# Attention of layer 1 in one pass over eight tiles, two heads' 8-bit probabilities in one transposing DMA

## The chip, the cores and the metric

One core of a Trainium2 chip (trn2) runs the whole program. The metric is the device time of one execution in microseconds; the median of three runs stands for a kernel. A trace of one execution, with the duration of each instruction, lies beside the times.

## The reference, cut to what matters

The program is a stack of four layers over `x` (16 x 64 tokens, 256 wide, so 1024 rows), each of a cross attention and a feed-forward part, with a layer norm ahead of each and a residual behind it. The change touches layer 1's attention alone:

```python
q = (x @ Wq + bq).reshape(1, B * N, H, hd)          # H = 16 heads of hd = 16
kv = (cond @ Wkv + bkv).reshape(1, -1, 2, H, hd)
q = _fq_sym(q * scale, axis=-1)                     # 8-bit steps: round(q / s) * s, s = max|q| / 127
k = _fq_sym(k, axis=-1); v = _fq_sym(v, axis=2)
attn = softmax(einsum('bhqd,bhkd->bhqk', q, k))
attn = _fq_unsigned(attn, axis=-1)                  # round(attn / s) * s, s = max(attn) / 255
out = einsum('bhqk,bhkd->bhqd', attn, v)
x = x + out.reshape(B, N, C) @ Wp + bp
```

All 1024 queries attend to all 1024 keys, in each of 16 heads. The quantised probabilities are the integers 0 to 255.

## The kernel before, in words

The 1024 queries are eight tiles of 128 rows. `attention1` (L778) is called twice, once for each half of four tiles; each call is a block of its own with a barrier behind it, and `program` (L2159) closes the semaphores after both. Keys, values and weights are in SBUF by then: `m.kT` (the keys transposed, three bf16 parts of 16 rows in 64 rows a head, two heads to 128 partitions), `m.v1`, `m.w1q`, `m.w1p`.

The head of a call: the layer norm of the four tiles (L88 to L104), their transposes on TensorE (L107), copies of them to `xT` by ScalarE (L958) and VectorE (L1030), the output bias added into `x` (L1033), the query projection of all four tiles (L918 to L923), the bias of the queries (L985) and the quantising of tile 0 (L988 to L1001), whose rounding is written three times into `q_int` (L1000). TensorE turns `q_int` (L890), and ScalarE copies it to `qT` (L945).

Then come 64 units, one for each tile and head. TensorE writes the scores of a unit, 128 x 1024, into one of three pairs of PSUM banks (L875). VectorE takes the maximum of each row (L1007). GpSimd makes the bias of the exp of it, minus maximum times scale plus ln 255 (L860). ScalarE takes the exp of the scores with that bias and writes int16 (L965); it rounds, so the value is the 8-bit probability, and the sum of the row is accumulated beside it. VectorE casts the integers to bf16, two units behind (`BACK`, L1013). SyncE's queue transposes 128 x 1024 bf16 in SBUF with a DMA into `aT` (L850), six buffers (`NA`). TensorE multiplies them with the values six units behind the scores (`LAG`, L885), eight products of 16 columns, into its columns of bank 6.

Every engine works through a list in a fixed order, with waits on semaphores. The work of the tiles beside the units has places in that list, by head number (L836): VectorE scales the output of the tile before at head 5 (L1015), quantises the next queries at head 8, and adds the projected output to `x` at head 11 (L1024). TensorE turns the output at head 7 (L905), projects it at head 9 (L912; it waits for ScalarE's copy at L953, which stands in ScalarE's list behind the exp of head 7), and turns the next queries at head 12 (L896); ScalarE copies these at head 13. At the end of each half the last tile's values, scaling, turning, projection and addition are alone. A product of fp32 operands is two matmul instructions in the trace.

Of the kernel before, what the change touches and what calls it, by code (L numbers as in the profile page):

```python
# [13 lines left out]
BF16 = mybir.dt.bfloat16  # L14
# [55 lines left out]
class Norm:  # L70
# [17 lines left out]
    def vector(self, nc, dve, x):  # L88
        for j in range(HT):
            nc.vector.bn_stats(self.stats[:, j, :], x[:, j, :]).then_inc(self.s_stats, 1)  # L90
        dve.wait_ge(self.s_stats, HT)
        for j in range(HT):
            nc.vector.bn_aggr(self.moments[:, j, :], self.stats[:, j, :]).then_inc(self.s_moments, 1)  # L93
        dve.wait_ge(self.s_std, 1)
        nc.vector.reciprocal(self.rstd[:, :], self.std[:, :]).then_inc(self.s_rstd, 1)
        dve.wait_ge(self.s_rstd, 1)
        for j in range(HT):
            nc.vector.tensor_scalar(self.xn[:, j, :], x[:, j, :], self.moments[:, j, 0:1],  # L98
                                    self.rstd[:, j:j + 1], ALU.subtract, ALU.mult).then_inc(self.s_xn, 1)
# [678 lines left out]
def attention1(nc, sems, m, bank, half):  # L778

# [3 lines left out]
    NA = 6  # L786
    BACK = 2
    with ExitStack() as ctx:
        def sb(name, shape, dt=F32):
            return ctx.enter_context(nc.sbuf_tensor(f"{name}_{half}", shape, dt))  # L790

        norm = Norm(nc, ctx, sems, f"a1_{half}")
        xT = sb("a1_xT", [P, KD, HTOK])
        qf = sb("a1_qf", [P, HT, D])
        q_max = sb("a1_qmax", [P, HT, H1])
        q_scale = sb("a1_qscale", [P, HT, H1])
        q_neg = sb("a1_qneg", [P, HT, H1])
        q_inv = sb("a1_qinv", [P, HT, H1])
        q_int = sb("a1_qint", [P, HT, H1, QROWS], BF16)
        qT = sb("a1_qT", [P, H1 // 2, HTOK], BF16)  # L800
        top = sb("a1_top", [P, NA])
        bias = sb("a1_bias", [P, NA])
        a_int = sb("a1_probs_int", [P, NA, T], I16)
        den = sb("a1_den", [P, HT, H1])
        inv = sb("a1_inv", [P, HT, H1])
        a = sb("a1_probs", [P, NA, T], BF16)
        aT = sb("a1_probsT", [P, NA, NT, P], BF16)
        o = qf
        oT = xT

        s_xT = sems("a1_xT_psum")
        s_xT_sb = sems("a1_xT_sbuf")
        s_q = sems("a1_q_psum")
        s_qb = sems("a1_q_biased")
        s_chain = sems("a1_chain")
        s_zero = sems("a1_q_zeroed")
        s_qi = sems("a1_q_int")
# [6 lines left out]
        s_a = sems("a1_probs")  # L824
        s_aT = [sems(f"a1_probsT{i}") for i in range(NA)]
# [7 lines left out]
        units = [(h, j) for j in range(HT) for h in range(H1)]  # L833
        NU = len(units)

        SCALE_OUT, NEXT_Q, TURN_OUT, PROJECT, ADD, TURN_Q = 5, 8, 7, 9, 11, 12  # L836

        def scores_at(u):

            return (u + 1) % NS  # L840

        with nc.Block() as block:
            @block.sync
            def _(sp):

                for u in range(NU):
                    sp.wait_ge(s_a, u + 1)
                    if u >= NA:
                        sp.wait_ge(s_o, u - NA + 1)
                    sp.dma_start_transpose(aT[:, u % NA, :, :], a[:, u % NA, :]).then_inc(s_aT[u % NA], 16)  # L850

            @block.gpsimd
            def _(pool):
                nc.gpsimd.memset(q_int[:, :, :, 3 * N1:QROWS], 0.0).then_inc(s_zero, 1)

                for u, (h, j) in enumerate(units):
                    pool.wait_ge(s_top, u + 1)
                    if u >= NA:
                        pool.wait_ge(s_exp, u - NA + 1)
                    nc.gpsimd.tensor_scalar(bias[:, u % NA:u % NA + 1], top[:, u % NA:u % NA + 1], q_neg[:, j, h:h + 1], LN255,  # L860
                                            ALU.mult, ALU.add).then_inc(s_bias, 1)

            @block.tensor
            def _(pe):
                def scores(u):
                    h, j = units[u]
                    rows = slice(h % 2 * QROWS, h % 2 * QROWS + 3 * N1)
                    if h == 0:
                        pe.wait_ge(s_qT_sb, j + 1)
                    if u == 2:  # L870
                        pe.wait_ge(s_qb, HT)
                    if u >= NS:
                        pe.wait_ge(s_exp, u - NS + 1)
                    for c in range(2):
                        mm = nc.tensor.matmul(bank[2 * scores_at(u) + c][:, :], qT[rows, h // 2, j * P:(j + 1) * P],  # L875
# [3 lines left out]
                def values(u):  # L879
                    h, j = units[u]  # L880
                    pe.wait_ge(s_aT[u % NA], 16 * (u // NA + 1))
                    if h == 0 and j:
                        pe.wait_ge(s_on, j)
                    for c in range(NT):
                        mm = nc.tensor.matmul(bank[6][:, h * N1:(h + 1) * N1],  # L885
                                              aT[:, u % NA, c, :], m.v1[:, c, h * N1:(h + 1) * N1],
                                              start=(c == 0), stop=(c == NT - 1))
                    mm.then_inc(s_o, 1)

                def turn_q(j):  # L890

                    pe.wait_ge(s_qi, j + 1)
                    if j >= 2:
                        pe.wait_ge(s_x, j - 1)
                    for p in range(H1 // 2):
                        mm = nc.tensor.transpose(bank[7][:, :].bitcast(BF16)[:, p * P:(p + 1) * P],  # L896
                                                 q_int[:, j, 2 * p:2 * p + 2, :].rearrange("p h r -> p (h r)"), m.identb[:, :])
                    mm.then_inc(s_qT, 1)

                def turn_out(j):  # L900

                    pe.wait_ge(s_on, j + 1)
# [24 lines left out]
                for u in range(NU + LAG):
                    j, h = u // H1, u % H1
# [1286 lines left out]
```

## Time and profile before

| | us |
|---|---|
| median of 3 runs | 1238.0 |
| lowest and highest | 1236.8, 1239.74 |
| the profiled execution, its own time | 1239.74 |
| its span, first to last instruction | 1237.9 |
| TensorE busy | 915.5 (74%) |
| VectorE busy | 815.4 (66%) |
| ScalarE busy | 522.4 (42%) |
| GpSimd busy | 68.8 (6%) |

The mean granted clock of TensorE was 0.749. TensorE's busy time counts pipelined matmuls from start to modelled end, so a high share does not say that it is at its peak, while one of VectorE does say much. Engine shares are means over many stages with different limits; the attention of layer 1 lies between 213 and 485 us of the span, and it is read alone.

### The profile page before, as it was taken

The page shows a single profiled execution, that of the slowest core. Times are in us where ns is not written, and L with a number is a line of the kernel's source. Part 1 is how long each engine was busy: PE and PEld are TensorE (multiplying, and loading weights), DVE is VectorE, ACT ScalarE, POOL GpSimd, SP SyncE. Part 2 cuts the span into 40 slices and gives each one's busy share as a digit, 9 for nine tenths or more (in the row PEclk, how much of TensorE's full clock was granted, in tenths as well). Part 3 has the DMA queues.
Part 4 walks back from the last instruction along what each step waited for, and adds up shares of the span by engine and source line. Part 5 has one row for each costly group of instructions (what it writes and reads, how often), then busy time and mean ns, then how long its engine had stood idle before and what let it go on. Part 6 is the DMA issues. An engine that isn't in the chain of part 4 may idle for free. (4 is left out here: it accounts for less than half of the span.)

```text
span 1237.9 us, 15644 instructions
## 1 busy us (share of the span) xinstructions
PE 915.5 (74%) x5735; PEld 601.8 (49%) x5735; DVE 815.4 (66%) x1398; ACT 522.4 (42%) x764; POOL 68.8 (6%) x169
## 2 busy tenths in 40 slices
PE   5357865688858884737447999928981899699997
PEld 3246632233232331424336888704540454578886
DVE  5896555899859986676755444465626571477876
ACT  2665323578737773323313443323332244233332
POOL 0000000122202220000000000020002000000000
PEclk9567667655565555767657999958995799589999
DMA  9240000388918884000000000080007100111101
GB/s 326 111 106 1 2 1 1 65 154 151 162 30 156 154 154 69 1 1 1 1 0 1 1 1 1 1 145 11 1 1 131 25 1 1 52 39 52 52 26 35
DMA packets 174252, 68.72 MB, mean 56 GB/s; under 512 B 143072, under 2 KB 169824, under 8 KB 174176
## 3 DMA queue, kind: packets, MB, share of 16 engines
q1 hardware_dynamic: 173760, 67.58, 26.1%
q8 instruction: 46, 0.75, 0.2%
q10 hardware_dynamic: 416, 0.13, 0.1%
q14 instruction: 30, 0.25, 0.1%
HBM read 26.67 MB, written 7.41 MB: 28 GB/s over the span
## 5 line engine op out<-in xcount | busy, mean ns | idle before, releaser
L965 ACT ACTIVATE a_probs_int<-banks,a_bias,a_qscale 128x1024 int16<-128x1024 f32 x128 | 154.0, 1204 | 48.3 <-POOL a_bias L860 48.3
L1007 DVE TENSOR_REDUCE a_top<-banks 128x1 f32<-128x1024 f32 x128 | 155.4, 1216 | 12.6 <-PE banks L875 12.6
L875 PE MATMUL banks<-kT,a_qT 48*128 48x512 bf16 x256 | 127.9, 606 | 29.4 <-ACT a_probs_int L965 16.4
L1722 PE MATMUL banks<-a_e,a_values 128*72 128x256 f32 x512 | 126.9, 392 | 2.2 <-ACT a_out L1764 1.7
L1775 ACT ACTIVATE a_e<-banks 128x1024 f32<-128x1024 f32 x64 | 65.3, 1023 | 127.7 <-PE banks L1701 127.7
L1824 DVE TENSOR_REDUCE a_negtop<-banks 128x4 bf16<-128x1024 f32 x64 | 76.1, 1218 | 55.6 <-PE banks L1690 55.2
L885 PEld LDWEIGHTS banks<-v,a_probsT 128*128 128x128 bf16 x1024 | 37.4, 106 | 114.1 <-DMA a_probsT<-a_probs 67.3
L1722 PEld LDWEIGHTS banks<-a_e,a_values 128*72 128x72 f32 x512 | 69.5, 145 | 45.6 <-issue 16.6
L1690 PE MATMUL banks<-a_kop,a_qop 48*128 48x256 bf16 x256 | 31.1, 336 | 54.0 <-DMA a_qop<-q_parts_dram 43.9
L885 PE MATMUL banks<-v,a_probsT 128*128 128x16 bf16 x1024 | 49.0, 177 | 15.3 <-DMA a_probsT<-a_probs 15.0
L1538 DVE TENSOR_TENSOR f_hidden<-f_gelu,banks 128x512 f32<-128x512 f32 x32 | 22.0, 688 | 55.4 <-ACT f_gelu L1508 55.4
L860 POOL TENSOR_SCALAR a_bias<-a_top,a_qneg 128x1 f32<-128x1 f32 x128 | 46.9, 367 | 200.2 <-DVE a_top L1007 189.8
L1799 DVE RECIPROCAL a_inv<-a_out 8x512 f32<-8x512 f32 x8 | 26.8, 3344 | 46.8 <-ACT a_out L1764 46.7
L2056 DVE SCALAR_TENSOR_TENSOR x<-banks,f_comb,x 128x256 f32<-128x256 f32 x128 | 55.5, 476 | 0.2 <-PE banks L1950 0.2
L1925 PE MATMUL banks<-f_xT_high,f_w_high 128*128 128x512 f32 x136 | 54.7, 402 | 0.4 <-ACT f_score L1972 0.4
L1013 DVE CAST a_probs<-a_probs_int 128x1024 bf16<-128x1024 int16 x128 | 53.2, 415 | 2.1 <-ACT a_probs_int L965 2.1
L1925 PE MATMUL banks<-f_xT_low,f_w_high 128*128 128x512 f32 x136 | 54.4, 400 | 0.0
L1925 PE MATMUL banks<-f_xT_high,f_w_low 128*128 128x512 f32 x136 | 53.9, 396 | 0.0
L1462 PE MATMUL banks<-f_xT_high,f_w_high 128*128 128x512 f32 x128 | 51.4, 401 | 1.2 <-DVE f_xT_low L1531 1.2
L1462 PE MATMUL banks<-f_xT_low,f_w_high 128*128 128x512 f32 x128 | 51.1, 399 | 0.0
L1462 PE MATMUL banks<-f_xT_high,f_w_low 128*128 128x512 f32 x128 | 50.8, 397 | 0.0
L1690 PEld LDWEIGHTS banks<-a_kop,a_qop 48*128 48x128 bf16 x256 | 9.4, 103 | 79.3 <-issue 59.0
(298 smaller groups left out, 1917.5 us busy)
## 6 DMA issues: line engine op xcount, KB each, us to landing
f_w_raw<-in_L_ffn_experts_gate_up SPq DMA_DIRECT2D x16, 256.0 KB, 2.7
k_parts_dram<-c_parts SPq DMA_DIRECT2D x1, 3072.0 KB, 9.3
a_kop<-k_parts_dram SPq DMA_DIRECT2D x4, 768.0 KB, 10.9
w2T<-in_L_ffn_w_gating SPq DMA_DIRECT2D x2, 1024.0 KB, 10.0
a_probsT<-a_probs SPq DMA_TRANSPOSE x128, 3.4
f_w_raw<-in_L_ffn_experts_down SPq DMA_DIRECT2D x16, 128.0 KB, 2.6
q_parts_dram<-a_parts SPq DMA_DIRECT2D x4, 384.0 KB, 4.9
a_qop<-q_parts_dram SPq DMA_DIRECT2D x8, 192.0 KB, 3.5
```

The source lines that it names most:

```text
L860: nc.gpsimd.tensor_scalar(bias[:, u % NA:u % NA + 1], top[:, u % NA:u % NA + 1], q_neg[:, j, h:h + 1], LN255, ALU.mult, ALU.add).then_inc( ...
L875: mm = nc.tensor.matmul(bank[2 * scores_at(u) + c][:, :], qT[rows, h // 2, j * P:(j + 1) * P], m.kT[rows, h // 2, c * 512:(c + 1) * 512], ...
L885: mm = nc.tensor.matmul(bank[6][:, h * N1:(h + 1) * N1], aT[:, u % NA, c, :], m.v1[:, c, h * N1:(h + 1) * N1], start=(c == 0), stop=(c == ...
L965: nc.scalar.activation(a_int[:, u % NA, :], m.two_banks[scores_at(u)][:, :], ACT.Exp, bias=bias[:, u % NA:u % NA + 1], scale=q_scale[:, j, ...
L1007: nc.vector.tensor_reduce(top[:, u % NA:u % NA + 1], m.two_banks[scores_at(u)][:, :], X, ALU.max).then_inc(s_top, 1)
L1013: nc.vector.tensor_copy(a[:, u % NA, :], a_int[:, u % NA, :]).then_inc(s_a, 1)
L1462: mm = nc.tensor.matmul(bank[2 * gu + n % 2][:, :], left, right, start=(i == 0), stop=(i == len(ops) - 1))
L1722: mm = nc.tensor.matmul(bank[6][0:VC, s * D:(s + 1) * D], values_of[:, j % 2, c, s, h * VC:(h + 1) * VC], e[:, u % NE, e_, c, :], start=(h ...
L1775: nc.scalar.activation(e[:, u % NE, :, :, :].rearrange("p e c n -> p (e c n)"), m.two_banks[place["exp", u]][:, :], ACT.Exp, scale=N3 ** - ...
L1824: nc.vector.tensor_reduce(neg[:, u, :], m.two_banks[n % NB][:, :].rearrange("p (i n) -> p i n", n=D), X, ALU.max, negate=True).then_inc(s_ ...
L1925: mm = nc.tensor.matmul(bank[2 * gu + n % 2][:, :], left, right, start=(i == 0), stop=(i == len(ops) - 1))
L2056: ins = nc.vector.scalar_tensor_tensor(m.x_all[:, t, :], out, comb[:, t, expert - 1:expert], m.x_all[:, t, :], ALU.mult, ALU.add)
```

## The change

`attention1` is called once, for all eight tiles, 128 units. In it:

- The exp writes uint8, into every second byte of a 128 x 1024 int16 buffer: the even unit the low bytes, the odd unit the high bytes. One transposing DMA then carries two units (64 instead of 128). VectorE's cast is gone.
- Behind the DMA, GpSimd copies each unit's bytes, two apart, to bf16 in `aT` (three pairs of buffers). The values run ten units behind the scores, not six.
- The bias of the exp is made by VectorE, right behind the maximum and after a wait for it, not by GpSimd.
- The queries are made tile by tile inside the loop, a tile ahead: normalising (VectorE, head 0), turning x (TensorE, head 1), its copy (ScalarE, behind exp 1), projection (TensorE, head 3), quantising (VectorE, head 5), the two repeats and the scale by GpSimd (behind its unit 2), turning q (TensorE, behind the scores of head 13), its copy (ScalarE, behind exp 13). Turned queries take a place in the ring of the three score buffers.
- Both biases, of the queries and of the output, are a third product of the projection (a row of ones times the bias).
- The output of the tile before: scaled at head 10, turned at 12 (its copy behind exp 12), projected at 13 ahead of the turning of q, added at 15.
- The layer norms of both halves stand in the one head; `attention1` and `ffn1` share one set of semaphores.

The diff, cut to its core:

```diff
-def attention1(nc, sems, m, bank, half):
+def attention1(nc, sems, m, bank):
     NS = 3
-    NA = 6
-    BACK = 2
+    NA = 4
+    NV = 3
+    NB = 6
+    LAG = 10
+    NU = NT * H1
+    APPLY, TURN_X, PROJECT_Q, QUANTISE, REPEAT_Q = 0, 1, 3, 5, 2
+    SCALE_OUT, TURN_OUT, PROJECT, TURN_Q, ADD = 10, 12, 13, 13, 15
+    products = [("q", 0)]
+    for u in range(NU):
+        products.append(("s", u))
+        if u % H1 == TURN_Q and u // H1 + 1 < NT:
+            products.append(("q", u // H1 + 1))
...
             def _(sp):
-                for u in range(NU):
-                    sp.wait_ge(s_a, u + 1)
-                    if u >= NA:
-                        sp.wait_ge(s_o, u - NA + 1)
-                    sp.dma_start_transpose(aT[:, u % NA, :, :], a[:, u % NA, :]).then_inc(s_aT[u % NA], 16)
+                for k in range(NU // 2):
+                    sp.wait_ge(s_exp, 2 * k + 2)
+                    if k >= NA:
+                        sp.wait_ge(s_a, 2 * (k - NA) + 2)
+                    sp.dma_start_transpose(twoT[:, k % NA, :, :], two[:, k % NA, :]).then_inc(s_twoT[k % NA], 16)
...
             def _(pool):
+                def repeat_q(n):
+                    pool.wait_ge(s_qr, n + 1)
+                    nc.gpsimd.tensor_scalar(q_scale[:, n, :], q_scale4[:, n, :], 0.25, 1.0, ALU.mult, ALU.mult).then_inc(s_qs, 1)
+                    for i in range(1, 3):
+                        nc.gpsimd.tensor_copy(q_int[:, n % 2, :, i * N1:(i + 1) * N1], q_int[:, n % 2, :, 0:N1]).then_inc(s_qi, 1)
...
+                for u in range(NU):
+                    pool.wait_ge(s_twoT[k % NA], 16 * (k // NA + 1))
+                    if k >= NV:
+                        pool.wait_ge(s_o, u - 2 * NV + 1)
+                    nc.gpsimd.tensor_copy(aT[:, k % NV, e_, :, :].rearrange("p c q -> p (c q)"),
+                                          twoT[:, k % NA, :, :].rearrange("p c q -> p (c q)").bitcast(U8)
+                                          .rearrange("p (n two) -> p n two", two=2)[:, :, e_]).then_inc(s_a, 1)
...
+                def project_q(n):
+                    pe.wait_ge(s_xT_sb, n + 1)
+                    nc.tensor.matmul(right, m.ones[0:1, :], m.bq1[0:1, :], start=True, stop=False)
+                    for k in range(KD):
+                        mm = nc.tensor.matmul(right, xT[:, n % 2, k, :], m.w1q[:, k, :], start=False, stop=(k == KD - 1))
+                    mm.then_inc(s_q, 1)
...
+                for n, (kind, i) in enumerate(products):
+                    if kind == "q":
+                        turn_q(n, i)
+                    else:
+                        scores(n, i)
+                        if i >= LAG:
+                            values(i - LAG)
+                        j, h = i // H1, i % H1
+                        if h == TURN_X and j + 1 < NT:
+                            turn_x(j + 1)
+                        if h == PROJECT_Q and j + 1 < NT:
+                            project_q(j + 1)
                         if h == TURN_OUT and j:
                             turn_out(j - 1)
                         if h == PROJECT and j:
                             project(j - 1)
...
             def _(act):
-                    nc.scalar.activation(a_int[:, u % NA, :], m.two_banks[scores_at(u)][:, :], ACT.Exp, bias=bias[:, u % NA:u % NA + 1],
+                    nc.scalar.activation(two[:, k % NA, :].bitcast(U8).rearrange("p (n two) -> p n two", two=2)[:, :, u % 2],
+                                         m.two_banks[place["s", u]][:, :], ACT.Exp, bias=bias[:, u % NB:u % NB + 1],
                                          scale=q_scale[:, j, h:h + 1], accum_out=den[:, j, h:h + 1]).then_inc(s_exp, 1)
+                    if h == TURN_X and j + 1 < NT:
+                        x_copy(j + 1)
                     if h == TURN_OUT and j:
                         out_copy(j - 1)
-                    if h == TURN_Q + 1 and j + 1 < HT:
+                    if h == TURN_Q and j + 1 < NT:
                         q_copy(j + 1)
...
             def _(dve):
                 def top_of(u):
                     dve.wait_ge(s_s, u + 1)
-                    if u >= NA:
-                        dve.wait_ge(s_bias, u - NA + 1)
-                    nc.vector.tensor_reduce(top[:, u % NA:u % NA + 1], m.two_banks[scores_at(u)][:, :], X, ALU.max).then_inc(s_top, 1)
-
-                def to_bf16(u):
-                    dve.wait_ge(s_exp, u + 1)
-                    if u >= NA:
-                        dve.wait_ge(s_aT[u % NA], 16 * (u // NA))
-                    nc.vector.tensor_copy(a[:, u % NA, :], a_int[:, u % NA, :]).then_inc(s_a, 1)
+                    if h == 0:
+                        dve.wait_ge(s_qs, j + 1)
+                    nc.vector.tensor_reduce(top[:, at], m.two_banks[place["s", u]][:, :], X, ALU.max, negate=True).then_inc(s_top, 1)
+                    dve.wait_ge(s_top, u + 1)
+                    if u >= NB:
+                        dve.wait_ge(s_exp, u - NB + 1)
+                    nc.vector.tensor_scalar(bias[:, at], top[:, at], q_scale[:, j, h:h + 1], LN255, ALU.mult, ALU.add).then_inc(s_bias, 1)
...
+                for u in range(NU):
+                    j, h = u // H1, u % H1
+                    if h == APPLY and j + 1 < NT:
+                        apply(j + 1)
+                    if h == QUANTISE and j + 1 < NT:
+                        quantised(j + 1)
+                    if h == SCALE_OUT and j:
+                        scale_out(j - 1)
+                    if h == ADD and j:
+                        add(j - 1)
+                    top_of(u)
```

## Rows read from the trace of the kernel before

**Rows 1.** Stretches of the stage: us, busy (count) by engine, PEclk, DMA share.

```profile
212.96:227.99 15.03, 9.00 (x37) 6.76 (x38) 9.37 (x31) 3.85 (x5) 0.95 (x1) 0.67 0.00 0
227.99:337.62 109.63, 91.27 (x638) 31.27 (x636) 103.54 (x163) 85.42 (x136) 23.48 (x64) 0.51 0.84 145
337.62:348.60 10.98, 4.67 (x46) 2.92 (x46) 1.72 (x5) 1.92 (x4) 0.00 (x0) 0.50 0.46 88
348.60:485.40 136.80, 105.25 (x720) 41.27 (x720) 114.64 (x198) 91.19 (x144) 24.42 (x65) 0.52 0.71 124
```

**Rows 2.** Groups of instructions, 213 to 486 us: busy us, mean ns | idle.

```profile
L1007 DVE TENSOR_REDUCE a_top<-banks 128x1 f32<-128x1024 f32 x128 | 155.4, 1216 | 12.6 <-PE banks L875 12.6
L965 ACT ACTIVATE a_probs_int<-banks,a_bias,a_qscale 128x1024 int16<-128x1024 f32 x128 | 154.0, 1204 | 48.3 <-POOL a_bias L860 48.3
...
L1013 DVE CAST a_probs<-a_probs_int 128x1024 bf16<-128x1024 int16 x128 | 53.2, 415 | 2.1 <-ACT a_probs_int L965 2.1
...
L1000 DVE TENSOR_SCALAR a_qint<-a_qf 128x256 bf16<-128x256 f32 x24 | 5.6, 288 | 0.3
...
L1026 DVE TENSOR_TENSOR x<-x,banks 128x256 f32<-128x256 f32 x8 | 3.3, 413 | 7.1 <-PE banks L912 7.1
...
L994 DVE TENSOR_SCALAR a_qscale<-a_qmax 128x16 f32<-128x16 f32 x8 | 1.4, 174 | 0.3
```

**Rows 3.** Timeline in the loop: start us, us, engine, line, operation.

```profile
418.00 1.03 PE L875 MATMUL banks<-kT,a_qT 48*128 48x512 bf16 x2
...
419.28 1.03 PE L875 MATMUL banks<-kT,a_qT 48*128 48x512 bf16 x2
...
420.74 1.22 DVE L1007 TENSOR_REDUCE a_top<-banks 128x1 f32<-128x1024 f32 x1
...
422.20 1.22 DVE L1007 TENSOR_REDUCE a_top<-banks 128x1 f32<-128x1024 f32 x1
...
422.45 1.20 ACT L965 ACTIVATE a_probs_int<-banks,a_bias,a_qscale 128x1024 int16<-128x1024 f32 x1 [0.17 <-POOL a_bias L860]
...
423.80 1.03 PE L875 MATMUL banks<-kT,a_qT 48*128 48x512 bf16 x2
```

**Rows 4.** Timeline where the loop starts in the second half.

```profile
366.60 1.03 PE L875 MATMUL banks<-kT,a_qT 48*128 48x512 bf16 x2 [2.58 <-ACT a_probs_int L965]
...
367.67 1.22 DVE L1007 TENSOR_REDUCE a_top<-banks 128x1 f32<-128x1024 f32 x1 [0.22 <-PE banks L875]
```

**Rows 5.** Timeline of side work, second tile of the second half.

```profile
397.56 0.24 DVE L1017 RECIPROCAL a_inv<-a_den 128x16 f32<-128x16 f32 x1
...
398.18 1.21 DVE L1007 TENSOR_REDUCE a_top<-banks 128x1 f32<-128x1024 f32 x1
...
402.58 0.41 DVE L992 TENSOR_REDUCE a_qmax<-a_qf 128x16 f32<-128x256 f32 x1
...
404.02 0.61 ACT L953 ACTIVATE a_xT<-banks,v_scale 128x128 f32<-128x128 f32 x2
...
404.69 2.07 PE L912 MATMUL banks<-w1p,a_xT 128*128 128x256 f32 x4 [0.45 <-ACT a_xT L953]
405.01 1.22 DVE L1007 TENSOR_REDUCE a_top<-banks 128x1 f32<-128x1024 f32 x1
...
406.69 1.03 PE L875 MATMUL banks<-kT,a_qT 48*128 48x512 bf16 x2
...
410.74 1.01 PE L896 MATMUL banks<-identb,a_qint 128*128 128x128 bf16 x8
```

**Rows 6.** Timeline of the stage behind: a scaling by a pointer scalar.

```profile
491.35 0.23 DVE L1223 TENSOR_SCALAR f_gscale<-f_amax,w_scale 128x4 f32<-128x4 f32 x1
```

**Rows 7.** The line of the transposing DMA: issue to landing.

```profile
DMA to landing us min/median/max: 3.0/3.4/5.1
```

**Rows 8.** Groups on GpSimd, whole span: its copies.

```profile
L1638 POOL COPY a_values<-ctxT 128x128 f32<-128x128 f32 x16 | 4.5, 318 | 147.0 <-PE banks L1722 146.9
...
L1625 POOL COPY a_spread<-ident 8x64 f32<-8x64 f32 x2 | 0.5, 230 | 0.1
```

More of the change, by code:

```diff
@@ L800, in attention1 @@
[L800 to L811, printed above, removed]
+            return ctx.enter_context(nc.sbuf_tensor(name, shape, dt))
@@ new lines, in attention1 @@
+        norms = [Norm(nc, ctx, sems, f"a1_{half}") for half in range(HALVES)]
+        root = sb("a1_sqrt_warm", [P, 1])
+        xT = sb("a1_xT", [P, 2, KD, P])
+        q_max = sb("a1_qmax", [P, NT, H1])
+        q_scale4 = sb("a1_qscale4", [P, NT, H1])
+        q_scale = sb("a1_qscale", [P, NT, H1])
+        q_inv = sb("a1_qinv", [P, NT, H1])
+        qf = sb("a1_qf", [P, D])
+        q_int = sb("a1_qint", [P, 2, H1, QROWS], BF16)
+        qT = sb("a1_qT", [P, 2, H1 // 2, P], BF16)
+        top = sb("a1_top", [P, NB])
@@ L823, in attention1 @@
         s_exp = sems("a1_exp")
-        s_a = sems("a1_probs")
-        s_aT = [sems(f"a1_probsT{i}") for i in range(NA)]
+        s_twoT = [sems(f"a1_pairT{i}") for i in range(NA)]
+        s_a = sems("a1_probsT")
         s_o = sems("a1_out")
@@ L832, in attention1 @@
         s_x = sems("a1_x")
[L833 to L840, printed above, removed]
+        left, right = bank[7][:, 0:D], bank[7][:, D:2 * D]
         with nc.Block() as block:
@@ L863, in _, with free_banks, scores @@
             @block.tensor
             def _(pe):
-                def scores(u):
-                    h, j = units[u]
+                def free_banks(n):
+                    if n >= NS:
+                        kind, i = products[n - NS]
+                        pe.wait_ge({"q": s_qT_sb, "s": s_exp}[kind], i + 1)
+                def scores(n, u):
+                    h, j = u % H1, u // H1
                     rows = slice(h % 2 * QROWS, h % 2 * QROWS + 3 * N1)
+                    free_banks(n)
@@ L868, in scores @@
                     if h == 0:
                         pe.wait_ge(s_qT_sb, j + 1)
[L870 to L873, printed above, removed]
                     for c in range(2):
[L875 removed]
+                        mm = nc.tensor.matmul(bank[2 * (n % NS) + c][:, :], qT[rows, j % 2, h // 2, :],
@@ L2158, in program @@
                     sems.close()
-                for stage in (attention1, ffn1):
-                    sems = Sems(nc)
-                    for half in range(HALVES):
-                        m.take_half(half)
-                        stage(nc, sems.of_half(half), m, bank, half)
-                    sems.close()
+                sems = Sems(nc)
+                attention1(nc, sems, m, bank)
+                for half in range(HALVES):
+                    m.take_half(half)
+                    ffn1(nc, sems.of_half(half), m, bank, half)
+                sems.close()
             sems = Sems(nc)
```

214 lines of the change are left out of this document (104 added, 110 removed).

## Prediction

> **What bounds the kernel now.** I read the busy time by stretch first. The first-layer attention runs twice, half by half: a head of 15.03 us, 109.63 us in which the 64 units of a half run, a tail of 10.98 us, and the same again, 272.4 us in all [rows 1]. In the long stretch VectorE is busy 103.54 of 109.63 us, ScalarE 85, and TensorE "91" at a granted clock of 0.51, its 1.2 GHz level. The groups of instructions give what a unit costs VectorE: a maximum of 1216 ns and a cast of 415 ns [rows 2].
>
> The timeline then gives the rhythm of a unit [rows 3]. Maxima start every 1.46 us (420.74, 422.20). TensorE, when nothing holds it, issues one unit's scores and another's values in 1.28 us (418.00 to 419.28), so at this clock it has 0.18 us to spare in each. The ring of three score buffers is: maximum to exp 1.71 us (420.74 to 422.45), exp to the next scores in that buffer 1.35 (422.45 to 423.80), scores to their maximum 1.07 (366.60 to 367.67) [rows 3, 4]. That is 4.13 us for three units, 0.26 less than three periods. So VectorE sets the pace, but TensorE is right behind it, and no score tile is ready early unless VectorE pauses.
>
> VectorE does pause, for side work, and that hides TensorE's side work. Quantising takes 2.43 us (402.58 to 405.01); meanwhile all three buffers fill, and TensorE projects from 404.69 to 406.69 and is back before VectorE has used them up [rows 5]. Four tiles in 109.63 us are 27.4 us each: 16 x 1.465 = 23.4, side work of VectorE 2.43 + 0.62 (397.56 to 398.18) + 0.33 (the add's 0.413 [rows 2] less an overlap of 0.08, below) = 3.4, stalls only 0.6.
>
> **The change, part by part.**
>
> 1. *Unit on VectorE.* The cast goes; the tiny bias operation comes over from GpSimd. It must wait for the maximum. No row shows it at this size on VectorE; the nearest, a scaling with a pointer scalar, takes 0.23 us [rows 6]; one without a pointer 0.17 [rows 2]. Back-to-back operations overlap by some 0.08: maximum and cast are 1.63 us of work in a period of 1.46, with two joints. Period: 1.216 + 0.03 (the wait) + 0.23 - 0.08 = 1.40 us. The bounds are 1.34, by the 0.17, and 1.46, at which the bias costs as much as the cast did. Maximum to exp falls from 1.71 to 1.51. The ring becomes 1.51 + 1.35 + 1.07 = 3.93 against 4.20.
>
> 2. *Side work of VectorE, per tile.* Quantising loses two small operations of 0.17 with their waits and two of three roundings of 0.288 [rows 2], 0.2 each in a row: 2.43 - 0.42 - 0.4 = about 1.65; scaling 0.6, adding 0.33 stay; one normalising pass, 0.35 by the size of the add, comes into the loop. 2.93 instead of 3.4.
>
> 3. *Side work of TensorE, per tile.* Now each tile has its own turning of x (0.5) and query projection in the loop, and both projections get a bias product of two more fp32 instructions. Four such instructions took 2.00 us to the next scores [rows 5], 0.43 each and 0.3 around them: six take 2.86 (bound 3.0). The turning of q is 1.0 (410.74) [rows 5]. Sum 0.5 + 2.86 + 1.0 + 0.5 + 2.86 = 7.7 us, where the loop had 3.5. With 16 x 1.28 it is 28.2, more than VectorE's 25.3.
>
> 4. *Where it stands, which matters more.* After the scores of head 13 TensorE projects the previous tile, turns q, and only then gives the scores of head 14. The projection waits for ScalarE's copy, which stands behind the exp of head 12. Clock from the start of maximum 12: exp at 1.51, 1.19 us of it, copy 0.61 [rows 5], so TensorE starts at 3.37; + 2.86 + 0.97 + 1.07 = 8.27 us until maximum 14 can start. VectorE wants it at 2.80: **a stall of 5.5 us**, with no pause of VectorE ahead of it to hide it; ScalarE's q copy waits in the same line. At head 3 the query projection waits for the copy of x behind exp 1: from the start of maximum 1, 1.51 + 1.19 + 0.38 + 0.06 = 3.14, + 2.86 + 1.07 = 7.1, wanted at 4.20: **a stall of 2.9 us**. The quantising comes after it, at head 5, too late to hide it. The two short turnings (heads 1 and 12) lie behind the 0.6 and 0.35 us pauses and cost nothing; without these, up to 0.5 each.
>
> 5. *A tile:* 16 x 1.40 + 2.93 + 8.4 = 33.7 us against 27.4. Tile 0 has no earlier output (only the turning of q, whose buffer in the ring costs 1.1): 28.4. Tile 7 has no next queries: 27.8. Sum 6 x 33.7 + 28.4 + 27.8 = **258.4** against 2 x 109.5 = 219.
>
> 6. *GpSimd and the DMA.* 128 transposes become 64 of the same size, so the engines' share of 0.84 [rows 1] halves, and the landing stays within 3.0 to 5.1 us [rows 7]. GpSimd converts 1024 elements per unit. The nearest rows: 318 ns on the mean for 128 elements and 230 for 64, so 1.4 ns each at most and 1.55 us for 1024; the whole 318 scaled by eight gives 2.54 [rows 8]. The 64-element copy has 8 partitions, so the slope is rough; I take 1.55, as a long copy bears its start once. The low end is no cost at all, since it is hidden. Ten units of lag are some 14 us or more; exp to values is 1.35 + 3.4 + 2 x 1.55 = 7.9 plus a partner's 1.4, so it is hidden, up to 2.0 us per copy (16 x 2.0 + 1.3 for the repeats and the scale = 33.3 a tile). If not, GpSimd sets the pace. The Trainium skill, GPSIMD Engine Reference, Performance versus the Vector engine, gives 1.8 cycles an element at 1.2 GHz as the best case of its loop: an estimate from that page is 1.54 us plus the start, a tile of about 29 us, hidden here too, but it would bind in the case without starvation below. Its Engine selection section calls one-input work roughly line-rate, 0.85 us by the same clock.
>
> 7. *ScalarE* writes bytes two apart. Its exp took 1204 ns to int16 [rows 2]; nothing shows a byte store. Same time is the low end; doubled, 2.4, ScalarE would bind at 16 x 2.4 + 2 = 40 us a tile. I take 1204, as an operation whose output type differs little in these rows.
>
> 8. *Once instead of twice.* The second head (15.0), the first tail (11.0) and one clearing of semaphores (0.8) go. The new head: fewer transposes, six products instead of the eight that the first bias waited for, less rounding, but two GpSimd repeats: 12.9. The new tail, from the last exp: exp 1.35 + landing 3.4 + two copies 3.1 + values 0.4 + scaling 0.5 + turning 0.7 + copy 0.7 + projection 2.8 + adding 0.5 = 13.5.
>
> Sum: 12.9 + 258.4 + 13.5 - 0.8 = 284.0 against 272.4, **+11.6 us**. Against the profiled execution (1239.7, span 1237.9 and 1.8 around it) that is 1251.3. The median shown is 1238.0, 1.7 lower, so 1249.6; I take 2.6 off for stretches where dense fp32 products raise the clock: **1247**.
>
> **Rivals.**
>
> *TensorE's clock (faster).* TensorE now runs 3.8 us of dense work at head 13. In the heads dense fp32 work raised the clock: 0.67 on the mean there, against 0.51 behind it [rows 1]; at 2.4 GHz the streamed part of each product halves: the projection 1.5, the turning 0.6, scores to maximum 0.63. The stalls are then 3.37 + 1.5 + 0.6 + 0.63 - 2.80 = 3.3 and 1.2, a tile 29.8, the sum 230 + 25 = 255: -17, so 1221. It decides if TensorE keeps 2.4 GHz across the two projections. The Trainium skill, TensorE: Matmul & The Clock Gate, What's actually happening, says that the default is the throttled state and activity releases it. By that rule the denser stage would gain. Against: the long stretches stayed at 0.51 though TensorE's busy time was 83% [rows 1], and it idles 1 to 2 us ahead of each projection.
>
> *No starvation (much faster).* If the detours of TensorE hide as now, a tile is 25.3, the stage 226: -46, 1192. For: rows 5 show it hidden. Against: it was hidden behind a pause of 2.43 us that has moved.
>
> *GpSimd (slower).* At 2.54 us a copy a tile is 16 x 2.54 + 1.3 = 41.9, the stage 362: 1327. It decides from 2.0 us. For: its own rows bear no conversion and no odd stride; against: the slope.
>
> *Byte stores (slower).* As in 7: over 1300.
>
> **How the numbers follow.** The forecast case, both stalls at 1.2 GHz, gets 0.52 (1236 to 1260: the bias operation's bounds are 128 x 0.06 = 8 us each way, the projections' add 2); the clock 0.17; no starvation 0.13; GpSimd 0.10; byte stores 0.03; the change doing partly nothing, or sums cancelling within 0.2%, 0.05. A measurement of this kernel can tell about 0.2%, 2.5 us. Faster: 0.17 + 0.13 + 0.02 of the forecast case's low end + 0.02 = 0.34; same: 0.06 of that case + 0.03 = 0.09; slower: 0.44 + 0.10 + 0.03 = 0.57. The range reaches down over the clock case to 1205 and up to 1262; left out are GpSimd, byte stores and most of the third case.
>
> **What would show it.** Right: once per tile a wait of VectorE's maximum for TensorE's scores of 5 to 6 us and one near 3 us; maxima 1.40 us apart elsewhere; the granted clock near 0.5 in the loop; GpSimd's copy near 1.5 us with idle time on its sequencer. Wrong: waits of VectorE under 1 us, a clock near 1.0 across the projections, or a GpSimd copy above 2 us with TensorE waiting for it.

## The result, and the profile after

The changed kernel takes 1263.1 us (median of 4 runs, 1262.5 to 1264.6) against 1238.3 (4 runs) for the kernel before on the same chip: ratio 1.020, 95% interval 1.0185 to 1.022. It is 24.8 us slower; 9 were forecast, and 1263 lies just above the range.

The stage's stretches of the changed kernel, cut where [rows 1] cut them (start, first maximum, last exp, last add; columns as there):

```profile
212.22:226.87 14.65, 5.99 (x21) 2.97 (x22) 6.13 (x25) 4.46 (x7) 1.50 (x4) 0.50 0.00 0
226.87:496.90 270.03, 221.11 (x1412) 84.97 (x1412) 203.07 (x318) 175.72 (x284) 133.63 (x146) 0.51 0.34 62
496.90:509.43 12.53, 5.43 (x40) 3.12 (x40) 1.10 (x3) 1.92 (x4) 3.52 (x4) 0.50 0.11 21
```

Together 297.2 us, where four such stretches made 272.4. The halved DMA share (0.34 against 0.84 [rows 1]) bought nothing: VectorE was busy for 94% of the long stretch before and is for 75% of it now. The groups say what it does instead (213 to 515 us: busy us, mean ns | idle ahead, by releaser):

```profile
L1055 DVE TENSOR_REDUCE a_top<-banks 128x1 f32<-128x1024 f32 x128 | 155.6, 1216 | 65.3 <-PE banks L902 64.3
L1011 ACT ACTIVATE a_probs_pair<-banks,a_bias,a_qscale 128x1024 uint8<-128x1024 f32 x128 | 154.6, 1208 | 76.5 <-DVE a_bias L1059 71.6
L881 POOL CAST a_probsT<-a_probs_pairT 128x1024 bf16<-128x1024 uint8 x128 | 131.4, 1043 | 140.1 <-DMA a_probs_pairT<-a_probs_pair 73.4 <-PE banks L913 66.0
...
L1059 DVE TENSOR_SCALAR a_bias<-a_top,a_qscale 128x1 f32<-128x1 f32 x128 | 27.4, 214 | 4.5
...
L929 PE MATMUL banks<-bq,ones 1*128 1x256 f32 x16 | 9.7, 709 | 4.0 <-ACT a_xT L987 4.0
...
L1039 DVE TENSOR_SCALAR a_qscale<-a_qmax 128x16 f32<-128x16 f32 x8 | 6.3, 790 | 0.3
L101 DVE TENSOR_SCALAR a_xn<-x,a_ln_moments,a_ln_rstd 128x256 f32<-128x256 f32 x8 | 5.9, 742 | 0.0
...
L1047 DVE TENSOR_SCALAR a_qint<-a_qf 128x256 bf16<-128x256 f32 x8 | 4.3, 537 | 0.3
```

Two things are to be seen. The maxima now wait 64.3 us for scores, 12.6 before [rows 2]. And two of VectorE's small operations, the same as in [rows 2], have grown: the one of 174 ns takes 790, the rounding of 288 takes 537; nobody forecast that. A third, the normalising of 409 ns before, takes 742.

The two waits of a tile, in the timeline of the changed kernel (start us, us, engine, line, operation, idle before). Head 3:

```profile
330.61 1.21 DVE L1055 TENSOR_REDUCE a_top<-banks 128x1 f32<-128x1024 f32 x1
330.95 1.22 PE L929 MATMUL banks<-bq,ones 1*128 1x256 f32 x2 [0.29 <-ACT a_xT L987]
...
332.10 2.08 PE L931 MATMUL banks<-w1q,a_xT 128*128 128x256 f32 x4
...
334.11 1.03 PE L902 MATMUL banks<-kT,a_qT 48*128 48x512 bf16 x2
...
335.18 1.23 DVE L1055 TENSOR_REDUCE a_top<-banks 128x1 f32<-128x1024 f32 x1 [3.11 <-PE banks L902]
```

Head 13:

```profile
352.45 0.61 ACT L997 ACTIVATE a_outT<-banks,v_scale 128x128 f32<-128x128 f32 x2
...
353.12 1.22 PE L955 MATMUL banks<-bp,ones 1*128 1x256 f32 x2 [1.40 <-ACT a_outT L997]
354.26 2.07 PE L957 MATMUL banks<-w1p,a_outT 128*128 128x256 f32 x4
...
356.13 1.06 PE L940 MATMUL banks<-identb,a_qint 128*128 128x128 bf16 x8
357.12 1.03 PE L902 MATMUL banks<-kT,a_qT 48*128 48x512 bf16 x2
...
358.19 1.23 DVE L1055 TENSOR_REDUCE a_top<-banks 128x1 f32<-128x1024 f32 x1 [5.27 <-PE banks L902]
```

Read these as chains: copy, projection, turning, scores, maximum, each starting where the last lets go. Both stalls are where the prediction put them, at the maximum of the next head (4 and 14), 3.1 and 5.3 us for 2.9 and 5.5.

And the longer operations, with GpSimd's conversions beside them:

```profile
336.87 1.04 POOL L881 CAST a_probsT<-a_probs_pairT 128x1024 bf16<-128x1024 uint8 x1 [0.24 <-PE banks L913]
337.01 0.93 DVE L1039 TENSOR_SCALAR a_qscale<-a_qmax 128x16 f32<-128x16 f32 x1
...
361.17 1.04 POOL L881 CAST a_probsT<-a_probs_pairT 128x1024 bf16<-128x1024 uint8 x1 [0.24 <-PE banks L913]
...
361.29 1.06 DVE L101 TENSOR_SCALAR a_xn<-x,a_ln_moments,a_ln_rstd 128x256 f32<-128x256 f32 x1
```

Each began just behind a conversion's start and ended just behind its end: 337.94 against 337.91, and 362.35 against 362.21. In the head of the stage, where GpSimd converts nothing, the same two lines took 0.17 and 0.41 us.

A full tile takes 35.8 us between the maxima of head 4 in two tiles (335.18 and 370.98). By the starts of the maxima that is 16 x 1.38 = 22.1 of rhythm; 4.65 of side work (quantising 2.70, scaling 0.62, adding 0.34, normalising 0.99); and 9.1 of stalls (3.19, 5.37, and 0.5 in two small ones, at heads 11 and 13, behind the scaling and behind the turning of the output). These stalls are counted from start to start of the maxima less 1.38, so they are 0.1 larger than the idle times in the lines.

### The profile page after: what moved, and what is told of

Read it like the earlier page. It is cut to its first block and busy times, and to the rows that moved or that the text cites. A ratio compares the mean times of both kernels' runs of the same rounds, so it can differ in the third digit from the quotient of the medians.

```text
span 1261.7 us, 15471 instructions
## 1 busy us (share of the span) xinstructions
PE 937.6 (74%) x5767; PEld 611.6 (48%) x5767; DVE 796.4 (63%) x1348; ACT 522.2 (41%) x769; POOL 158.6 (13%) x192
## 5 line engine op out<-in xcount | busy, mean ns | idle before, releaser
L1055 DVE TENSOR_REDUCE a_top<-banks 128x1 f32<-128x1024 f32 x128 | 155.6, 1216 | 65.3 <-PE banks L902 64.3
L1011 ACT ACTIVATE a_probs_pair<-banks,a_bias,a_qscale 128x1024 uint8<-128x1024 f32 x128 | 154.6, 1208 | 76.5 <-DVE a_bias L1059 71.6
L902 PE MATMUL banks<-kT,a_qT 48*128 48x512 bf16 x256 | 128.5, 613 | 29.9 <-ACT a_probs_pair L1011 27.8
L881 POOL CAST a_probsT<-a_probs_pairT 128x1024 bf16<-128x1024 uint8 x128 | 131.4, 1043 | 140.1 <-DMA a_probs_pairT<-a_probs_pair 73.4
L1822 ACT ACTIVATE a_e<-banks 128x1024 f32<-128x1024 f32 x64 | 65.3, 1024 | 127.3 <-PE banks L1748 127.3
L2025 ACT ACTIVATE f_silu<-banks 128x512 f32<-128x512 f32 x34 | 20.4, 599 | 64.6 <-PE banks L1972 64.6
```

What stands on the lines that cost most here:

```text
L881: nc.gpsimd.tensor_copy(aT[:, k % NV, e_, :, :].rearrange("p c q -> p (c q)"), twoT[:, k % NA, :, :].rearrange("p c q -> p (c q)").bitcast(U8)
L902: mm = nc.tensor.matmul(bank[2 * (n % NS) + c][:, :], qT[rows, j % 2, h // 2, :], m.kT[rows, h // 2, c * 512:(c + 1) * 512], start=True, s ...
L1011: nc.scalar.activation(two[:, k % NA, :].bitcast(U8).rearrange("p (n two) -> p n two", two=2)[:, :, u % 2], m.two_banks[place["s", u]][:, ...
L1055: nc.vector.tensor_reduce(top[:, at], m.two_banks[place["s", u]][:, :], X, ALU.max, negate=True).then_inc(s_top, 1)
L1822: nc.scalar.activation(e[:, u % NE, :, :, :].rearrange("p e c n -> p (e c n)"), m.two_banks[place["exp", u]][:, :], ACT.Exp, scale=N3 ** - ...
```

## The experiments

Theory: TensorE's detours cost what VectorE has no pause for, and GpSimd's conversions lengthen VectorE's work in SBUF. Rivals: the clock, GpSimd in series, and single terms that I had sized wrongly. All ratios are against the kernel before on the same chip.

**e1: both biases left out.** The K = 1 products are gone, so neither bias enters the result. The diffs here are cut to their core.

```diff
-nc.tensor.matmul(right, m.ones[0:1, :], m.bq1[0:1, :], start=True, stop=False)
-nc.tensor.matmul(right, m.ones[0:1, :], m.bp1[0:1, :], start=True, stop=False)
```

> Leaves both biases of layer 1's attention (of the queries and of the output) out of the computation. Starvation theory: each projection is shorter by its bias product, 1.14 us in the trace of the changed kernel (353.12 to 354.26), and it lies wholly in a stall, so seven tiles lose 2 x 1.14 and head and tail 1.14 each: 18 us less, 1245. The stalls ahead of VectorE's maxima fall from 5.3 and 3.1 us to 4.1 and 2.0. Rival, the GpSimd path sets the pace: no change, 1263.

Measured 1246.1 us, ratio 1.007 (1.004 to 1.010): 17.0 less. The maxima's wait fell from 64.3 to 48.2 us, the two stalls from 3.11 to 1.96 and from 5.27 to 4.13, 1.15 each. A bias product thus lies wholly on the path, and costs 1.14 us (its two instructions, from the start to the next product, 353.12 to 354.26), not the 0.86 of the forecast.

**e2: GpSimd converts 16 of 1024 elements.** The rest of `aT` stays zero, so the values' products are mostly left out of the result, not of TensorE's work.

```diff
-nc.gpsimd.tensor_copy(aT[:, k % NV, e_, :, :]..., twoT[:, k % NA, :, :]...[:, :, e_])
+nc.gpsimd.tensor_copy(aT[:, k % NV, e_, 0, 0:16], twoT[:, k % NA, 0, 0:16]...[:, :, e_])
```

> GpSimd converts 16 elements of each unit instead of 1024 and clears its output once; the rest of the probabilities counts as zero in the values. Theory of a shared path: VectorE's SBUF operations in the loop (L1039 790 ns, L101 742, L1047 537) go back to 174, 409 and 288, which gives 1.2 us a tile and some in the head: 9 us less, 1254, with the two stalls still at 5.3 and 3.1. Rival, values come late from GpSimd: 20 us or more less and the stalls gone. Rival, those operations are long for another reason: no change, and they stay long.

Measured 1253.4, ratio 1.013 (1.009 to 1.017): 9.8 less. The stalls stayed (64.5 us, longest 5.3), so values and conversions were not late. VectorE's groups went back:

```profile
L101 DVE TENSOR_SCALAR a_xn<-x,a_ln_moments,a_ln_rstd 128x256 f32<-128x256 f32 x8 | 3.2, 405 | 0.0
...
L1050 DVE TENSOR_SCALAR a_qint<-a_qf 128x256 bf16<-128x256 f32 x8 | 2.3, 293 | 0.3
...
L1042 DVE TENSOR_SCALAR a_qscale<-a_qmax 128x16 f32<-128x16 f32 x8 | 1.4, 175 | 0.3
```

That is 8 x (0.615 + 0.337 + 0.244) = 9.6 us of VectorE's time, and the loop, from the first maximum to the last, is 9.3 us shorter (259.2 us for 268.5). A full tile takes 34.1 us, with 2.9 of side work for 4.65. That the whole gain has nearly the same size is in part chance: the tail is another 1.6 us shorter, as its last conversions are short too, and 1.2 us are lost again outside the stage.

It is shown that the conversions lengthen these operations. The reason is given by the Trainium skill (SBUF — State Buffer, Who interferes with whom), and no run here tests it by itself: VectorE and GpSimd share a pair of ports into SBUF, whichever instruction takes them first holds them to its end, and the other is blocked. Copies, casts and tensor-scalar operations can take these ports, where their operands allow it; a two-input operation with both inputs in SBUF contends with a GpSimd instruction that reads SBUF; reductions, and two-input operations with one input in PSUM, do not contend. The trace agrees: the maxima (1216 ns) and the multiplication out of PSUM (424) did not change. One operation stands apart: the bias of 128 x 1, a tensor-scalar within SBUF, took 212 to 216 ns in all 128 instances of the changed kernel. Why it is spared is open.

**e3: detours laid over the pauses.** Same computation; quantising at head 12, the projection and the turning of q after it.

```diff
-APPLY, TURN_X, PROJECT_Q, QUANTISE, REPEAT_Q = 0, 1, 3, 5, 2
-SCALE_OUT, TURN_OUT, PROJECT, TURN_Q, ADD = 10, 12, 13, 13, 15
+APPLY, TURN_X, PROJECT_Q, QUANTISE, REPEAT_Q = 0, 1, 4, 12, 9
+SCALE_OUT, TURN_OUT, PROJECT, TURN_Q, ADD = 10, 13, 14, 15, 15
+COPY_OUT, COPY_Q = 11, 14
```

> Same work, other places: quantising at head 12, ScalarE's copy of the output behind exp 11, turning of the output at 13, projection at 14, turning of q at 15, query projection at 4. Starvation theory: VectorE's pause of 2.7 us now hides the projection; the stall of 5.3 goes, one of about 1 at the tile's end comes, the one of the query projection becomes 2.6. A tile falls from 35.8 to about 30.5, the kernel to 1225 (1218 to 1232). Rival, the sum of TensorE's work sets the pace wherever it stands: no change, 1263.

Measured 1239.2 (10 runs), ratio 1.002 (1.000 to 1.003): 24 less, and 14 short of what was expected. A full tile is 31.6 us, not 30.5, and tile 0 is 29.6 for 28.8; besides, 5.3 us less in six tiles would have given 1231, so the 1225 was set too low by its own tile. Its timeline shows where the stalls stayed:

```profile
330.21 1.22 DVE L1056 TENSOR_REDUCE a_top<-banks 128x1 f32<-128x1024 f32 x1 [2.76 <-PE banks L903]
...
347.37 0.42 DVE L1075 TENSOR_TENSOR x<-x,banks 128x256 f32<-128x256 f32 x1 [0.81 <-PE banks L958]
...
348.33 1.22 DVE L1056 TENSOR_REDUCE a_top<-banks 128x1 f32<-128x1024 f32 x1 [0.54 <-PE banks L903]
...
351.72 1.23 DVE L1056 TENSOR_REDUCE a_top<-banks 128x1 f32<-128x1024 f32 x1 [1.59 <-PE banks L903]
```

The query projection has no pause over it at head 4 and costs nearly what it did. Around head 13 the pause covers a part, and 2.9 us of the 5.3 remain. One pause of 1.6 us does not cover two detours of 3 and 1. Nor are the 24 us stalls alone: the maxima's wait fell from 64.3 to 39.8 us, the add's rose from 4.7 to 9.5, and at their new places the three lengthened operations took 230, 406 and 661 ns on the mean (790, 742 and 537 in the changed kernel), 6.2 us less in all. Position acts in both ways, on TensorE's detours and on what stands beside a conversion.

**e4: TensorE kept busy**, to try the clock. Four idle products a unit, none at head 9, go into unused columns of bank 6; nothing is left out.

```diff
+for _ in range(ND if i % H1 != LAG - 1 else 0):
+    nc.tensor.matmul(bank[6][:, D:2 * D], m.identb[:, :], m.v1[:, 0, :], start=True, stop=True)
```

> Four more bf16 products of 128 x 256 on TensorE behind each unit's values, into columns that nobody reads. Clock theory: TensorE's granted clock in the loop goes from 0.51 to 0.9 or more, both stalls fall by about 2 us each, and in spite of the added work the kernel falls by 20 to 30 us, to about 1238. Rival, the clock does not rise: TensorE needs 1.28 + 0.85 us for each unit at 1.2 GHz and becomes the bound, the kernel rises by 80 us or more.

Measured 1293.7, ratio 1.046 (1.040 to 1.052): between the two forecasts. Stretches of the loop (PEclk is the third number from the end):

```profile
230.00:330.00 100.00, 98.01 (x552) 38.89 (x550) 65.38 (x105) 56.04 (x88) 43.19 (x49) 0.50 0.30 56
330.00:350.00 20.00, 18.85 (x138) 9.55 (x136) 13.01 (x20) 12.45 (x21) 8.97 (x9) 0.76 0.28 49
350.00:430.00 80.00, 75.71 (x519) 32.48 (x518) 55.81 (x89) 47.00 (x76) 36.88 (x40) 0.63 0.33 59
```

For 100 us TensorE was busy 98 us and stayed at 0.50, 1.2 GHz. Then the clock rose now and then, and two score products took 0.60 us instead of 1.03. It fell back (1.03 again at 350.44), and the kernel stayed 31 us above the one without the filler. What decides the rise is left open.

**e5: e3 with the biases off TensorE, and kept.** VectorE adds the queries' bias while it reads the bank; GpSimd adds the output's bias to `x` once a tile.

```diff
+link(nc.vector.tensor_tensor(qf[:, :], right, m.bq1[:, :], ALU.add))
+nc.gpsimd.tensor_tensor(m.x_all[:, j, :], m.x_all[:, j, :], m.bp1[:, :], ALU.add).then_inc(s_xb, 1)
```

> The order of e3, and both biases are kept but taken off TensorE: VectorE adds the queries' bias ahead of quantising (0.42 us in the pause), GpSimd adds the output's bias to x once per tile after the normalising. Nothing is left out. Theory (what stays of the loss is TensorE's detours beyond the pauses of VectorE): the query projection's stall of 2.76 falls by 1.14, the stalls of 0.81, 0.54, 1.59 and 0.23 around the output projection fall by 1.14 + 0.42, VectorE gains 0.42 of work: a tile 31.6 - 1.14 - 1.56 + 0.42 = 29.3 us, the kernel 1239 - 18 = 1221 (1215 to 1228). Rival (the ScalarE copies and the waits for values set the stalls, the bias products lie beside them): under 5 us less, 1234 to 1240.

Measured 1226.7, ratio 0.991 (0.988 to 0.994): 12.6 below e3. The stall of the query projection fell from 2.76 to 1.51, those around head 14 from 2.9 to 1.4; a tile is 30.2. The 0.9 us a tile above the 29.3 expected is contention again, at a new place (two conversions run from 333.40 to 335.62):

```profile
333.86 0.86 DVE L1047 TENSOR_TENSOR a_qf<-a_qf,a_qinv 128x256 f32<-128x256 f32 x1
334.75 1.01 DVE L1051 TENSOR_SCALAR a_qint<-a_qf 128x256 bf16<-128x256 f32 x1
```

The multiplication now reads SBUF with both inputs and takes 0.86 us instead of 0.42; out of PSUM it was never lengthened. That is the other case of the Trainium skill's section, and e6 bears it out: there the same operation stands beside no conversion, and took 424 to 426 ns in all eight tiles.

**e6: the detours spread.** As e5, with the query projection at head 9, ahead of the scaling that TensorE's values wait for.

```diff
-APPLY, TURN_X, PROJECT_Q, QUANTISE, REPEAT_Q = 0, 1, 4, 12, 9
-SCALE_OUT, TURN_OUT, PROJECT, TURN_Q, ADD = 10, 13, 14, 15, 15
+APPLY, TURN_X, PROJECT_Q, QUANTISE, REPEAT_Q = 0, 2, 9, 11, 6
+SCALE_OUT, TURN_OUT, PROJECT, TURN_Q, ADD = 10, 12, 15, 14, 2
```

> As e5, but the detours are spread: the query projection stands at head 9, where VectorE scales the last tile's output before maximum 10 and TensorE's values wait for that scaling; quantising at 11; the turning of q at 14, the output projection at 15, so that the queries' copy lies beside it; the add in the next tile's head 2. Nothing is left out. Theory: a tile nears the larger of TensorE's sum (16 x 1.28 + 0.5 + 0.5 + 2.0 + 2.0 + 1.0 = 26.5) and VectorE's (16 x 1.38 + 3.3 = 25.4), with 1 to 1.5 us of stalls left: 27.5 to 28, so 1205 to 1212, 1209 likeliest. Rival (every detour over the 0.2 us slack of the ring costs in full wherever it stands, unless a pause lies over it): VectorE's 25.4 plus 2 x 1.5 + 0.7 = 29.1, 1219 or more.

Measured 1220.5, ratio 0.986 (0.983 to 0.988). A tile is 29.7 us. The theory's number (1205 to 1212) was missed and the rival's (29.1 us a tile, 1219 or more) met. Stalls of 0.88, 1.21, 1.39 and 0.42 remain, and the trace shows why: TensorE has an idle gap while the pause holds the exp back, and projects later, where no pause covers it.

```profile
331.47 0.66 PE L953 MATMUL banks<-ident,a_out 128*128 128x128 f32 x2 [0.52 <-DVE a_qf L1047]
...
334.42 1.03 PE L907 MATMUL banks<-kT,a_qT 48*128 48x512 bf16 x2 [1.01 <-ACT a_probs_pair L1014]
...
338.51 2.05 PE L960 MATMUL banks<-w1p,a_outT 128*128 128x256 f32 x4
...
341.57 1.23 DVE L1059 TENSOR_REDUCE a_top<-banks 128x1 f32<-128x1024 f32 x1 [1.39 <-PE banks L907]
```

**e7: each conversion done twice** in the changed kernel; nothing is left out.

> The changed kernel with each of GpSimd's conversions done twice in a row into the same place, the first for nothing: GpSimd's part of a unit goes from 1.04 to 2.1 us. Theory (GpSimd is off the path up to 2.0 us a unit; only its contention with VectorE grows): 16 x 2.1 + 1.3 and the waits between them, about 35 to 36.5 us a tile, just at the 35.8 of now, and up to 1.2 us more of lengthened work of VectorE: 1265 to 1285. Rival (the conversion stands in series with values and scores already): 128 x 1.04 = 133 us more, over 1350. Nothing is left out.

Measured 1273.1, ratio 1.029 (1.026 to 1.031): 10 more, where in series 133 were due. GpSimd is then busy nearly throughout, and the maxima wait as long as before; a full tile takes 35.4 us for 35.8. What grew is one wait in the tail, of the last scaling of the output, from 5.4 to 14.2 us:

```profile
L1060 DVE TENSOR_REDUCE a_top<-banks 128x1 f32<-128x1024 f32 x128 | 155.7, 1216 | 64.9 <-PE banks L907 64.1
...
L882 POOL CAST a_probsT<-a_probs_pairT 128x1024 bf16<-128x1024 uint8 x128 | 133.8, 1045 | 13.1 <-DMA a_probs_pairT<-a_probs_pair 11.6 <-PE banks L918 1.4
L886 POOL CAST a_probsT<-a_probs_pairT 128x1024 bf16<-128x1024 uint8 x128 | 133.5, 1043 | 8.2
...
L1073 DVE TENSOR_TENSOR a_out<-banks,a_inv 128x256 f32<-128x256 f32 x8 | 3.4, 424 | 14.4 <-PE banks L918 14.2
```

So in the loop a conversion of up to some 2 us is hidden, as the prediction had it. But GpSimd falls behind there, and the conversions that it still owes are paid at the end of the stage: that is 8.8 of the 10 us.

**e8: the projection in e6's idle gap.** Turning the output waits only for the one operation that reads the bank; copy behind exp 10, projection at 13, add at 15. Against e6:

```diff
-APPLY, TURN_X, PROJECT_Q, QUANTISE, REPEAT_Q = 0, 2, 9, 11, 6
+APPLY, TURN_X, PROJECT_Q, QUANTISE, REPEAT_Q = 0, 1, 9, 11, 6
-SCALE_OUT, TURN_OUT, PROJECT, TURN_Q, ADD = 10, 12, 15, 14, 2
+SCALE_OUT, TURN_OUT, PROJECT, TURN_Q, ADD = 10, 12, 13, 14, 15
-pe.wait_ge(s_qm, min(j + 3, NT))
+pe.wait_ge(s_qb, min(j + 3, NT))
```

> e6 with five places changed, nothing left out: turning of the output waits only for the first operation of quantising (it is the one that reads the bank), its copy stands behind exp 10 instead of 11, the output projection follows the scores of head 13 instead of 15, the add goes to head 15, the turning of x to head 1. In e6 TensorE stood idle 1.01 us ahead of the scores behind the quantising pause, waiting for the exp that the pause had delayed, and did its 2.05 us of projection later, where nothing covered it (stall 1.39). Theory: the projection now fills that idle time: the stalls of a tile go from 0.88 + 1.21 + 1.39 + 0.42 = 3.9 to about 2.4, a tile 29.7 to 28.2, the kernel 1220 - 12 = 1208 (1203 to 1214). Rival (TensorE's own sum with its joints is already the bound, so the stall only moves): 1217 to 1224.

Measured 1213.0 (5 runs), ratio 0.980, interval 0.978 to 0.982: 7.5 below e6 and **26 below the kernel before**. A tile is 28.2 us, as expected, so the rival that the stall only moves falls; the last tile quantises nothing and keeps a stall of 1.8 us at its projection, which is why 7.5 came and not 12. In the other tiles the maximum behind the projection starts 1.38 us after the one before it, without a stall:

```profile
329.04 0.67 PE L954 MATMUL banks<-ident,a_out 128*128 128x128 f32 x2
...
330.84 2.05 PE L961 MATMUL banks<-w1p,a_outT 128*128 128x256 f32 x4
...
332.83 1.03 PE L908 MATMUL banks<-kT,a_qT 48*128 48x512 bf16 x2
...
333.95 1.22 DVE L1061 TENSOR_REDUCE a_top<-banks 128x1 f32<-128x1024 f32 x1
```

**e9: e6's places, biases as products.**

> The placement of e6 with both biases as products, as in the change: it parts what placement gives from what the biases give. Nothing is left out. Theory (both add): e3 took 1239, e5 is 12 below it by the biases, e6 another 6 by the placement: 1239 - 6 = 1233, or counted from e6, 1220.5 + 8 x (2 x 1.14 - 0.42) = 1235; 1229 to 1238. Rival (the spread detours leave room, so a bias product is free there): 1222 to 1227.

Measured 1235.2, ratio 0.997 (0.996 to 0.9985). Places alone take 1263 to 1235; the biases off TensorE another 15. Both add. The trace says of what the 28 us of the places consist:

```profile
L1056 DVE TENSOR_REDUCE a_top<-banks 128x1 f32<-128x1024 f32 x128 | 155.7, 1217 | 46.9 <-PE banks L903 46.6
L101 DVE TENSOR_SCALAR a_xn<-x,a_ln_moments,a_ln_rstd 128x256 f32<-128x256 f32 x8 | 3.2, 405 | 0.0
L1048 DVE TENSOR_SCALAR a_qint<-a_qf 128x256 bf16<-128x256 f32 x8 | 2.3, 293 | 0.3
L1040 DVE TENSOR_SCALAR a_qscale<-a_qmax 128x16 f32<-128x16 f32 x8 | 1.4, 174 | 0.3
```

The maxima wait 17.7 us less (46.6 for 64.3), and the three operations are as short as in e2, 9.6 us less, though GpSimd converts as much as in the changed kernel. The new places took them out from beside the conversions; that was not aimed at, and some third of what the places gave is due to it.

## Why the prediction was wrong in size

The sign and the main mechanism were right. The numbers by its own steps, for the stage: 284.0 forecast, 297.2 less the 0.8 of step 8, so 296.4 measured, 12.4 more. (No row shows the 0.8 by itself; outside the stage the profiled execution is 1.0 us shorter than before.) With the 2.6 credited to the clock that makes 15 of the 16 us between 1247 and 1263; the last one is within the scatter of the runs.

1. *Unit.* 1.40 forecast, 1.38 measured; bias operation 214 ns for 230. Right.
2. *Side work of VectorE.* **The step that failed**: 2.93 us a tile, 4.65 measured. Quantising took 2.70 for 1.65, normalising 0.99 for 0.35; with the conversions short, in e2, the sum is 2.9 as forecast. The durations came from a trace in which GpSimd did nothing long beside them [rows 1, 8]; moved beside a conversion they wait for it. e2 gives 9.3 us of the loop for this term, which was priced at nothing and had no bound.
3. *Side work of TensorE.* Six products were put at 2.86 us (bound 3.0) and took 3.16 to the next scores (330.95 to 334.11), as the bias pair cost 1.14 instead of 0.86. Over sixteen projections that is 0.28 x 16 = 4.5 us of TensorE's time, a mis-sized term. At head 13 it was offset by luck, see 4.
4. *Stalls.* 5.5 and 2.9 forecast, 5.37 and 3.19 measured (start to start). Right, by place, cause and nearly by size. At head 13 two errors cancelled: the path from maximum 12 to maximum 14 took 8.44 us for 8.27, but VectorE wanted the scores only after 3.07 us for 2.80, as it had stalled at head 13 before. Missed were the two small ones, 0.5 us together: the short turning at head 12 was held to cost nothing, and nothing was said of TensorE's values of head 0, which wait up to 1.1 us for the scaled output.
5. *Tile.* 33.7 forecast, 35.8 measured; tile 0 28.8 for 28.4, tile 7 28.2 for 27.8; the long stretch 270.0 for 258.4, 11.6 more. Of these the lengthened operations are 9.3, the two small stalls 0.5 x 7 = 3.6, the two large ones 0.16 x 7 = 1.1, and the units give 2.6 back: 11.4.
6. *GpSimd and the DMA.* 1.04 us a conversion, below the 1.55 taken, and hidden (e7). Of the Trainium skill (GPSIMD Engine Reference) neither figure was met: the estimate from the best case in Performance versus the Vector engine was 1.54 us, that from the line-rate of Engine selection 0.85, and the 1.04 us measured lie between.
7. *ScalarE* wrote bytes two apart in 1208 ns for 1204. Right.
8. *Head and tail.* Tail 12.5 for 13.5; its two conversions took 2.0 us for 3.1. Head 14.65 for 12.9; the granted clock, 0.67 in the old head [rows 1], was 0.50 in the new one, which does a few products between waits where dense ones had been. That this is the whole of the 1.75 us was not tried. The 2.6 us off for a raised clock had no ground.

Of the rivals, the clock did not rise in the changed kernel (0.51 in the long stretch). The sum of that rival was slightly off: 3.14 + 1.5 + 0.63 - 4.20 is 1.1, where it says 1.2. No starvation was refuted by 64.3 us of waits, yet e8 shows what stood behind it: where detours lie over pauses, most of that time comes back (the maxima wait 23.4 us there). GpSimd's rival fell with e7, byte stores with the 1208 ns. The right question about GpSimd was not how long its copy is but whose operations it holds up. The section of the Trainium skill cited at e2 states this, and it spoke against the change. So did the trace of the kernel before, in a later layer whose rows the prediction does not use:

```profile
932.71 4.42 POOL L1629 MEMSET a_values<- 128x5184 f32 x1
...
934.50 3.75 DVE L98 TENSOR_SCALAR a_xn<-x,a_ln_moments,a_ln_rstd 128x256 f32<-128x256 f32 x4
```

Four normalising passes take 3.75 us there, where four took 1.38 elsewhere; the longest is 2.78 us, against 0.41 on the median of the line, and it fits one that waits for the end of GpSimd's memset at 937.13.

## What to carry to other kernels

When two engines run close to each other (here 28.2 and 25.3 us of work a tile, by the forecast), the place of a detour can be worth more than an instruction saved, 28 us against 15 here: lay each of TensorE's beside a pause of VectorE of its own length, and let the next wait name only what it needs. Before moving long work to GpSimd, list VectorE's tensor-scalar and two-input operations whose operands all lie in SBUF beside it, price each at up to one GpSimd instruction more (0.76 us at most in the changed kernel, beside 1.04), or place them where no such instruction runs, as e9 and e8 do. Durations taken from a trace hold only for the neighbours they had in it.

## What the hardware showed that was not expected

- VectorE's tensor-scalar on 128 x 16 took 174 ns alone and 0.93 us when it began behind the start of a 1.04 us conversion on GpSimd, ending 0.03 us after it; the 128 x 1 one of every unit kept its 212 to 216 ns throughout.
- A product with K = 1 cost TensorE no less than one with K = 128: the two fp32 instructions 1x256 of one took 1.14 us to the next product (353.12 to 354.26), while two products with K = 128, four instructions 128x256, took 1.87 (354.26 to 356.13).
- GpSimd converted 1024 uint8, read two bytes apart, to bf16 in 1043 ns; ScalarE's exp stored bytes two apart in 1208 ns, as fast as int16.
- With TensorE busy 98 of 100 us the granted clock stayed at 0.50, and rose only later (e4).
